# Sparse-attention projections: the row normalisation moved from VectorE to ScalarE (scale and shift form), ScalarE's program written out group by group

## The chip, the cores and the metric

One core of one Trainium2 chip runs the whole kernel. The metric is the device time of one execution in microseconds (us): the median of three runs of the kernel before is 2178.59 us (2174.86 to 2180.11).

## The reference, cut to what matters

The reference is a two-layer network on x of 2 batches x 2048 tokens x 128 features. In order: half a top-2 mixture of experts, a gated linear recurrence, again half a top-2 mixture, half an attention-and-MoE block, the sparse attention that this change touches, and the attention-and-MoE block again. Each takes a layer-normalised input and adds its result to x. For the sparse attention:

```python
def _layernorm(x, axis=-1, eps=1e-05):
    m = jnp.mean(x, axis=axis, keepdims=True)
    v = jnp.var(x, axis=axis, keepdims=True)
    return (x - m) / jnp.sqrt(v + eps)
...
        qkv = x @ w_qkv.T + b_qkv
        Q, K, V = jnp.split(qkv, 3, axis=-1)
        Q, K = (_rope(Q), _rope(K))
        iq = (x @ w_iq.T + b_iq).reshape(B, S, IDX_HEADS, IDX_DIM)
        ik = x @ w_ik.T + b_ik
        iw = x @ w_iw.T + b_iw
...
    x = x + _L1_attn_ref(_layernorm(x, axis=-1), L1_attn_w_qkv, ...)
```

The index queries and keys then choose 32 keys for each query, over which the attention runs.

## The kernel before, in words

`build` runs the layers one after the other. `sparse_attention` (L2220) first turns the row statistics of all 32 tiles of 128 tokens into `mean` and `rstd` (128x32 each), and then, for each of the two batches, runs `attention_project` (L2238) and `attention_select`. Each of them is a block of its own: all engines meet at its end, and in the scope's exit GpSimd clears the semaphores of the block one by one (L57).

`attention_project` handles 16 tiles in four groups (u = 0 to 3) of 512 tokens; h = u mod 2 names the half of each double buffer. For each group:

- VectorE normalises the rows, x minus mean times rstd, four instructions of 128x128 (`normalize`, L2293 to L2298), into `zs`.
- TensorE transposes them into PSUM (`transpose`, L2395 to L2400, bank `p_x`).
- ScalarE copies that twice (`copies`, L2439 to L2444): `zg` and the rounded high part `zh`. VectorE subtracts the high part from the bank for the low part `zl` (`low`, L2300).
- TensorE computes the values (L2415) and the head weights (L2419) from `zg`, and then nine products, four for the queries, keys and their swapped halves (`p_qk`) and five for the index queries and the index key (`p_i`), in turn: qk0, i0, qk1, i1, qk2, i2, qk3, i3, i4. Each is three matmuls of 128x512 (L2405 to L2407), as the weights and the input are split in high and low parts.
- ScalarE keeps each index product with its bias (`keep_index`, L2446 to L2450), and VectorE writes its low part (`queries_low` L2327, `keys_low` L2333). VectorE also adds biases to values and head weights (`keep_values`, L2304), multiplies the four rotary products with cos and sin (`rotate`, L2312) and sums them to `qt` and `kt` (`sum_parts`, L2321, both inputs in SBUF).

The order on each engine is written out by hand in its `turn` (VectorE L2341 to L2357, ScalarE L2452 to L2458, TensorE L2409 to L2428). In turn u, TensorE transposes group u + 1 first; VectorE normalises group u + 2 after `sum_parts` for `kt` and ahead of the last two low parts; ScalarE makes the copies of group u + 1 between index products 1 and 2. So TensorE's next turn begins with a wait for VectorE's normalisation. The index bank has two halves: product i(n) waits until VectorE has written the low part of i(n-2) (L2427). At the head of the block, VectorE normalises groups 0 and 1, while ScalarE makes `w_high` from the weights (L2437, 128x1152), and GpSimd from that `w_low` (L2376), which the first of the nine products waits for (L2422). GpSimd then adds the output bias to the tiles of x of each group once it is normalised (L2380, two SBUF inputs), and in the first batch fills the tie-break table (L2383 to L2386). `in_turns` (L2273) runs each engine's program as a loop of one pass over two turns, and two more turns written out behind it.

Of the kernel before, what the change touches and what calls it, by code (L numbers as in the profile page):

```python
# [6 lines left out]
P = 128  # L7
# [4 lines left out]
ALU = mybir.AluOpType  # L12
ACT = mybir.ActivationFunctionType
# [4 lines left out]
TILES = TOK // P  # L18
TPG = 4
# [921 lines left out]
QUARTERS = SEQ // GROUP  # L941
BTILES = SEQ // P
# [11 lines left out]
def btiles(buf, b, i, t=0, n=TPG):  # L954

    return buf[:, bass.ds(TPG * i + (BTILES * b + t), n), :]


def bcol(buf, b, i, t):
    return buf[:, bass.ds(TPG * i + (BTILES * b + t), 1)]  # L960
# [1277 lines left out]
def attention_project(nc, tag, g, b, x, mean, rstd, qt, kt, v, iqt, ikt, iw):  # L2238

    w = g.w3  # L2240
    with Scope(nc, tag) as s:
        zs = s.sb("zs", [P, 2, TPG, D])
# [2 lines left out]

        w_high, w_low = (s.sb(n, [P, (4 + IH + 1) * P], F32R) for n in ("w_high", "w_low"))
        rot = s.sb("rot", [P, 2, 2, GROUP])
        p_x = s.ps("p_x", [P, 2, GROUP])
        p_qk = s.ps("p_qk", [P, 2, GROUP])
        p_i = s.ps("p_i", [P, 2, GROUP])  # L2250
# [2 lines left out]
        normalized = s.counter("normalized")  # L2253
        transposed = s.counter("transposed", 2)
        copied = s.counter("copied")
        w_high_kept, w_split = s.sem("w_high_kept"), s.sem("w_split")
        counted = s.sem("counted")
        high_kept = s.counter("high_kept")
        split = s.counter("split", 2)
        turned = s.counter("turned")  # L2260
# [10 lines left out]
        NI = IH + 1  # L2271

        def in_turns(eng, turn):  # L2273


            with eng.Fori(0, QUARTERS // 2 - 1) as i:
                for h in range(2):
                    turn(2 * i + h, h, 2)
            for h in range(2):
                turn(QUARTERS - 2 + h, h, 1 - h)  # L2280

        @block.vector
        def _(dve):
            if b == 0:
                dve.wait_ge(g.pack_in[3], 16)
            dve.sem_inc(rotated.sem, 2)
            dve.sem_inc(summed.sem, 2)
            dve.sem_inc(value_kept.sem, 1)
            dve.sem_inc(weight_kept.sem, 1)
            dve.sem_inc(low_kept.sem, 2)  # L2290
            dve.sem_inc(split.sem, 2)

            def normalize(u, h):  # L2293
                dve.wait_ge(transposed.sem, transposed.free(u))
                for t in range(TPG):
                    last = nc.vector.tensor_scalar(zs[:, h, t:t + 1, :], btiles(x, b, u, t, 1), bcol(mean, b, u, t),
                                                   bcol(rstd, b, u, t), ALU.subtract, ALU.mult)
                last.then_inc(normalized.sem, 1)  # L2298

            def low(u, h):  # L2300
                dve.wait_ge(high_kept.sem, high_kept.ready(u))
                nc.vector.tensor_tensor(zl[:, h, :], p_x[:, h, :], zh[:, h, :].bitcast(F32), ALU.subtract).then_inc(split.sem, 1)

            def keep_values(u):  # L2304
                dve.wait_ge(valued.sem, valued.ready(u))
                nc.vector.tensor_tensor(v[:, bass.ds(TPG * u, TPG), :], p_v[:, :].rearrange("p (t d) -> p t d", d=D),
                                        w["v_b"].unsqueeze(1).to_broadcast([P, TPG, D]), ALU.add).then_inc(value_kept.sem, 1)
                dve.wait_ge(weighed.sem, weighed.ready(u))
                nc.vector.tensor_tensor(iw[:, bass.ds(TPG * u, TPG), :], p_w[:, :].rearrange("p (t h) -> p t h", h=IH),
                                        w["iw_b"].unsqueeze(1).to_broadcast([P, TPG, IH]), ALU.add).then_inc(weight_kept.sem, 1)  # L2310

            def rotate(u, n):  # L2312
                m, part = divmod(n, 2)
                if part == 0:
                    dve.wait_ge(summed.sem, summed.free(2 * u + m))
                dve.wait_ge(turned.sem, turned.ready(4 * u + n))
                nc.vector.scalar_tensor_tensor(rot[:, m, part, :], p_qk[:, part, :], w["qk_b"][:, n:n + 1],
                                               (g.cos, g.sin)[part][:, bass.ds(GROUP * u, GROUP)], ALU.add, ALU.mult)\
                    .then_inc(rotated.sem, 1)

            def sum_parts(u, m, out):  # L2321

                dve.wait_ge(rotated.sem, rotated.ready(4 * u + 2 * m + 1))
                nc.vector.scalar_tensor_tensor(out[:, bass.ds(GROUP * u, GROUP)], rot[:, m, 0, :], -1.0 if m else 1.0, rot[:, m, 1, :],
                                               ALU.mult, ALU.subtract if m else ALU.add).then_inc(summed.sem, 1)

            def queries_low(u, h, n):  # L2327
                part = iqt[ID:P, n, bass.ds(GROUP * u, GROUP)]
                dve.wait_ge(index_kept.sem, index_kept.ready(NI * u + n))
                nc.vector.scalar_tensor_tensor(part, p_i[ID:P, (h + n) % 2, :], w["iqk_b"][ID:P, n:n + 1], part.bitcast(F32),  # L2330
                                               ALU.add, ALU.subtract).then_inc(low_kept.sem, 1)

            def keys_low(u, h):  # L2333
                high = ikt[:, 0, bass.ds(GROUP * u, GROUP)]

                dve.wait_ge(index_kept.sem, index_kept.ready(NI * u + IH))
                nc.vector.scalar_tensor_tensor(ikt[:, 1, bass.ds(GROUP * u, GROUP)], p_i[:, (h + IH) % 2, :],
                                               w["iqk_b"][:, IH:IH + 1], high.bitcast(F32), ALU.add, ALU.subtract)\
                    .then_inc(low_kept.sem, 1)

            def turn(u, h, ahead):  # L2341
                keep_values(u)
                rotate(u, 0)
                rotate(u, 1)
                queries_low(u, h, 0)
                sum_parts(u, 0, qt)
                rotate(u, 2)
                queries_low(u, h, 1)
                if ahead > 0:
                    low(u + 1, 1 - h)  # L2350
                rotate(u, 3)
                queries_low(u, h, 2)
                sum_parts(u, 1, kt)
                if ahead > 1:
                    normalize(u + 2, h)
                queries_low(u, h, 3)
                keys_low(u, h)  # L2357

            for h in range(2):
                normalize(h, h)  # L2360
            low(0, 0)
            dve.wait_ge(g.tables_in, 32)
            in_turns(dve, turn)

        @block.sync
# [67 lines left out]
        @block.scalar  # L2433
        def _(act):
            if b == 0:
                act.wait_ge(g.pack_in[3], 16)
            nc.scalar.activation(w_high[:, :], w["qk_iqk"], ACT.Copy).then_inc(w_high_kept, 1)  # L2437

            def copies(u, h):  # L2439
                act.wait_ge(transposed.sem, transposed.ready(u))  # L2440

                act.wait_ge(weighed.sem, weighed.free(u))
                nc.scalar.activation(zg[:, h, :], p_x[:, h, :], ACT.Copy).then_inc(copied.sem, 1)
                nc.scalar.activation(zh[:, h, :], p_x[:, h, :], ACT.Copy).then_inc(high_kept.sem, 1)  # L2444

            def keep_index(u, h, n):  # L2446
                part = bass.ds(GROUP * u, GROUP)
                out = ikt[:, 0, part] if n == IH else iqt[:, n, part]
                act.wait_ge(indexed.sem, indexed.ready(NI * u + n))
                nc.scalar.activation(out, p_i[:, (h + n) % 2, :], ACT.Identity, bias=w["iqk_b"][:, n:n + 1]).then_inc(index_kept.sem, 1)  # L2450

            def turn(u, h, ahead):  # L2452
                for n in range(2):
                    keep_index(u, h, n)
                if ahead > 0:
                    copies(u + 1, 1 - h)
                for n in range(2, NI):
                    keep_index(u, h, n)  # L2458

            copies(0, 0)  # L2460
            in_turns(act, turn)


def attention_select(nc, tag, g, b, x, qt, kt, v, iqt, ikt, iw):
# [591 lines left out]
```

## Time and profile before

| | |
|---|---|
| median of three runs | 2178.59 us (2174.86 to 2180.11) |
| the profiled execution | 2178.87 us |
| its span, first to last instruction | 2177.1 us |
| TensorE busy | 1566.5 us (72%) |
| VectorE busy | 1537.5 us (71%) |
| ScalarE busy | 1124.0 us (52%) |
| GpSimd busy | 934.2 us (43%) |
| mean granted TensorE clock | 0.864 |

The engines are PE (TensorE's matmuls), PEld (its weight loads), DVE (VectorE), ACT (ScalarE), POOL (GpSimd) and SP (the queue of the transfers). A share of busy time is a mean over stages that have different limits; the two projections take some 125 us of the span, and what the change is worth has to be read from the order of time in them. A granted clock of 1.0 is 2.4 GHz, 0.5 is 1.2 GHz.

### The profile page before, as it was taken

To read this page: it belongs to the slowest core of one execution; us is meant where nothing else is said; L and a number is where in the kernel's file an instruction comes from. 1 tells how busy PE (TensorE), PEld (TensorE's weight loads), DVE (VectorE), ACT (ScalarE), POOL (GpSimd) and SP (SyncE) were. 2 spreads that over 40 slices of the span, in tenths; PEclk is the share of its full clock that TensorE was granted. 3 is DMA by queue.
4 is the path that set the end of the run, shared out by engine and by line. 5 is a ranking of instruction groups with operands and counts; after the bars stand their busy time and mean duration, and the time that the engine had idled before them with its cause. 6 is when DMAs were issued, how large, how long until landed. Compare 5 with 4: busy or idle time off the path is not lost. (4 is left out here: it accounts for less than half of the span.)

```text
span 2177.1 us, 27252 instructions
## 1 busy us (share of the span) xinstructions
PE 1566.5 (72%) x6887; PEld 1095.8 (50%) x6887; DVE 1537.5 (71%) x3991; ACT 1124.0 (52%) x1695; POOL 934.2 (43%) x772
## 2 busy tenths in 40 slices
PE   3879964848765898376547888867678888877572
PEld 3357752324522676255335666545455666654551
DVE  6227858485631686576975999899649889986778
ACT  2416643553332565224534888856248888853254
POOL 1645870140046487211114776644127666632021
PEclk9979986979677899677868999988879999988586
DMA  7322325000011332200010000000000000000001
GB/s 283 121 80 69 101 72 240 1 0 0 1 33 45 98 100 70 84 1 1 0 39 1 1 0 0 0 0 0 0 0 1 0 0 0 0 1 1 1 0 39
DMA packets 39524, 80.76 MB, mean 37 GB/s; under 512 B 13328, under 2 KB 21520, under 8 KB 38800
## 3 DMA queue, kind: packets, MB, share of 16 engines
q1 hardware_dynamic: 29072, 56.61, 7.5%
q0 software_dynamic: 9216, 19.02, 2.7%
q10 hardware_dynamic: 1152, 4.19, 0.5%
q8 instruction: 30, 0.49, 0.1%
q14 instruction: 54, 0.44, 0.1%
HBM read 39.64 MB, written 40.14 MB: 37 GB/s over the span
## 5 line engine op out<-in xcount | busy, mean ns | idle before, releaser
L2613 PE MATMUL ea_p_s<-e_ikt,ea_iqs 128*128 128x512 f32 x1024 | 298.7, 436 | 33.2 <-ACT ea_relu L2691 25.5
L2691 ACT ACTIVATE ea_relu<-ea_p_s 128x1024 f32<-128x1024 f32 x256 | 249.9, 1031 | 90.5 <-PE ea_p_s L2613 90.2
L2556 POOL TENSOR_TENSOR ea_score<-ea_relu,ea_score 128x1024 f32<-128x1024 f32 x96 | 227.9, 2390 | 90.8 <-DVE ea_prob L2806 86.4
L2613 PEld LDWEIGHTS ea_p_s<-e_ikt,ea_iqs 128*128 128x128 f32 x1024 | 193.3, 196 | 117.3 <-issue 38.9
L2556 POOL TENSOR_TENSOR ea_score<-ea_relu,e_tiebreak 128x1024 f32<-128x1024 f32 x64 | 151.2, 2381 | 101.7 <-DVE ea_score L2767 93.5
L2789 DVE MAX8 ea_cand<-ea_score 128x8 f32<-128x64 f32 x1024 | 183.1, 263 | 7.7 <-DVE ea_score L2767 7.7
L2698 ACT ACTIVATE ea_relu<-ea_relu,ea_early_weights 128x1024 f32<-128x1024 f32 x160 | 181.0, 1160 | 5.8 <-POOL ea_early_weights L2542 5.8
L2767 DVE SCALAR_TENSOR_TENSOR ea_score<-ea_relu,e_iw,ea_score 128x1024 f32<-128x1024 f32 x96 | 125.4, 1360 | 59.7 <-POOL ea_score L2556 40.3
L2619 PE MATMUL ea_p_l<-e_kt,ea_qs 128*128 128x512 f32 x256 | 128.3, 608 | 12.8 <-DVE g_x L2852 12.8
L2627 PE MATMUL ea_p_l<-g_ident,ea_prob 128*128 128x128 f32 x512 | 71.3, 299 | 81.2 <-ACT ea_prob L2702 81.2
L2634 PE MATMUL ea_p_l<-ea_probt,e_v 128*128 128x128 f32 x1024 | 124.9, 281 | 6.8 <-ACT ea_probt L2709 6.8
L2634 PEld LDWEIGHTS ea_p_l<-ea_probt,e_v 128*128 128x128 f32 x1024 | 119.7, 196 | 13.1 <-ACT ea_probt L2709 13.1
L2627 PEld LDWEIGHTS ea_p_l<-g_ident,ea_prob 128*128 128x128 f32 x512 | 63.2, 155 | 96.8 <-ACT ea_prob L2702 96.8
L2702 ACT ACTIVATE ea_prob<-ea_prob,ea_least 128x2048 f32<-128x2048 f32 x32 | 64.1, 2003 | 60.1 <-DVEq L2835 60.1
L768 POOL DMA_INDIRECT y_rows<-ce_outs,ce_name x80 | 85.7, 1071 | 21.2 <-issue 21.2
L768 POOL DMA_INDIRECT y_rows<-ae_outs,ae_name x80 | 85.6, 1070 | 21.2 <-issue 21.2
L561 POOL DMA_INDIRECT x_slots<-cx_xn,c_slot x64 | 62.1, 970 | 48.4 <-issue 48.1
L561 POOL DMA_INDIRECT x_slots<-ax_xn,a_slot x64 | 61.7, 964 | 48.9 <-SPq L55 29.7
L2619 PEld LDWEIGHTS ea_p_l<-e_kt,ea_qs 128*128 128x128 f32 x256 | 44.7, 192 | 57.1 <-DVE g_x L2852 35.2
L2709 ACT ACTIVATE ea_probt<-ea_p_l 128x1024 f32<-128x1024 f32 x64 | 62.6, 1023 | 16.6 <-PE ea_p_l L2627 13.3
L2536 POOL CAST ea_iqs<-e_iqt 128x256 fp32r (+1 forms) x32 | 29.3, 916 | 87.6 <-issue 51.0
L366 ACT ACTIVATE ce_hid<-ce_p_h,ce_bias 128x512 f32<-128x512 f32 (+1 forms) x96 | 57.2, 618 | 13.9 <-PE ce_p_h L334 12.6
(710 smaller groups left out, 4183.7 us busy)
## 6 DMA issues: line engine op xcount, KB each, us to landing
x_slots<-early_zeros SPq DMA_DIRECT2D x16, 650.0 KB, 7.5
y_rows<-early_zeros SPq DMA_DIRECT2D x16, 512.0 KB, 11.4
ae_rows<-x_slots SPq DMA_DIRECT2D x8, 650.0 KB, 5.3
ce_rows<-x_slots SPq DMA_DIRECT2D x8, 650.0 KB, 5.4
ae_weights<-w_top SPq DMA_DIRECT2D x16, 256.0 KB, 3.0
ce_weights<-w_top SPq DMA_DIRECT2D x16, 256.0 KB, 2.8
g_x<-x SPq DMA_DIRECT2D x4, 512.0 KB, 6.0
af_w1t<-w1t_top SPq DMA_DIRECT2D x1, 2048.0 KB, 8.9
```

Of the source, the lines that this page charges most:

```text
L561: pool.indirect_dma_start(g.x_slots, bass.IndirectOffsetOnAxis(ap=slot[:, k, t:t + 1], axis=0), xn[:, t, :], None).then_inc(scattered[t // ...
L768: pool.indirect_dma_start(g.y_rows, bass.IndirectOffsetOnAxis(ap=name[:, at:at + 1], axis=0), outs[:, at, :], None).then_inc(sent, 16)
L2556: nc.gpsimd.tensor_tensor(part, relu[:, k, :], part if k >= HALVES else tiebreak[:, side(k)], ALU.add)\
L2613: last = nc.tensor.matmul(p_s[:, k % 2, c * GROUP:(c + 1) * GROUP], iqs[:, h, :], ikt[:, part, at:at + GROUP], start=(part == 0), stop=(pa ...
L2619: last = nc.tensor.matmul(p_l[:, c * GROUP:(c + 1) * GROUP], qs[:, :], kt[:, c * GROUP:(c + 1) * GROUP], start=True, stop=True)
L2627: last = nc.tensor.transpose(p_l[:, k * P:(k + 1) * P], prob[:, k * P:(k + 1) * P], g.ident)
L2634: last = nc.tensor.matmul(p_l[:, 0:P], v[:, k, :], probt[:, k * P:(k + 1) * P], start=(k == 0), stop=(k == N - 1))
L2691: nc.scalar.activation(relu[:, k, :], p_s[:, k % 2, :], ACT.Relu).then_inc(rectified.sem, 1)
L2698: nc.scalar.activation(relu[:, k, :], relu[:, k, :], ACT.Copy, scale=early_weights[:, h:h + 1]).then_inc(weighed.sem, 1)
L2702: nc.scalar.activation(prob[:, :], prob[:, :], ACT.Exp, bias=least[:, :], scale=-1.0, accum_out=total[:, :]).then_inc(exped.sem, 1)
L2767: nc.vector.scalar_tensor_tensor(part, relu[:, k, :], weight(n, k // HALVES), part, ALU.mult, ALU.add)\
L2789: last = nc.vector.max(cand[:, k, :], score[:, par, :].rearrange("p (j k) -> p k j", k=SPANS)[:, k, :])
```

## The change

In `attention_project` VectorE's `normalize` goes. VectorE computes instead, once for each batch and for all 32 columns, `shift` = -mean x rstd (one instruction of 128x32), with a new semaphore `shift_ready`. ScalarE gets a `normalize` of its own, four activations of 128x128 with scale `rstd` and bias `shift`, each of which is one column. Its program is written out for the four groups without a loop, so that the columns are constants. ScalarE's order is now: wait for `shift_ready`; normalise groups 0 and 1; make `w_high`; copies of group 0; and in turn u: keep index products 0 and 1, copies of u + 1, keep index product 2, normalise u + 2, keep index products 3 and 4.

```diff
+        shift = s.sb("shift", [P, TILES])
...
+        shift_ready = s.sem("shift_ready")
...
-            def normalize(u, h):
-                dve.wait_ge(transposed.sem, transposed.free(u))
-                for t in range(TPG):
-                    last = nc.vector.tensor_scalar(zs[:, h, t:t + 1, :], btiles(x, b, u, t, 1), bcol(mean, b, u, t),
-                                                   bcol(rstd, b, u, t), ALU.subtract, ALU.mult)
-                last.then_inc(normalized.sem, 1)
-
...
                 sum_parts(u, 1, kt)
-                if ahead > 1:
-                    normalize(u + 2, h)
                 queries_low(u, h, 3)
                 keys_low(u, h)
 
-            for h in range(2):
-                normalize(h, h)
+            nc.vector.scalar_tensor_tensor(shift[:, :], mean[:, :], -1.0, rstd[:, :], ALU.mult, ALU.mult).then_inc(shift_ready, 1)
             low(0, 0)
...
-            nc.scalar.activation(w_high[:, :], w["qk_iqk"], ACT.Copy).then_inc(w_high_kept, 1)
+
+            def normalize(u, h):
+                act.wait_ge(transposed.sem, transposed.free(u))
+                for t in range(TPG):
+                    col = b * BTILES + TPG * u + t
+                    last = nc.scalar.activation(zs[:, h, t, :], x[:, col, :], ACT.Identity, bias=shift[:, col:col + 1],
+                                                scale=rstd[:, col:col + 1])
+                last.then_inc(normalized.sem, 1)
...
-            def turn(u, h, ahead):
+            act.wait_ge(shift_ready, 1)
+            for h in range(2):
+                normalize(h, h)
+            nc.scalar.activation(w_high[:, :], w["qk_iqk"], ACT.Copy).then_inc(w_high_kept, 1)
+            copies(0, 0)
+            for u in range(QUARTERS):
+                h = u % 2
                 for n in range(2):
                     keep_index(u, h, n)
-                if ahead > 0:
+                if u + 1 < QUARTERS:
                     copies(u + 1, 1 - h)
-                for n in range(2, NI):
+                keep_index(u, h, 2)
+                if u + 2 < QUARTERS:
+                    normalize(u + 2, h)
+                for n in range(3, NI):
                     keep_index(u, h, n)
-
-            copies(0, 0)
-            in_turns(act, turn)
```

## Rows read from the trace of the kernel before

**Rows 1.** Stretches, both projections: us, busy of each engine (instructions), clock, DMA share, GB/s
```profile
1108.20:1171.00 62.80, 47.56 (x188) 36.22 (x188) 45.80 (x72) 18.84 (x29) 14.16 (x7) 0.78 0.09 34
1546.90:1608.70 61.80, 45.98 (x188) 34.85 (x188) 45.79 (x72) 18.93 (x29) 6.98 (x5) 0.83 0.00 1
```

**Rows 2.** Order of time, second batch, turn 0 to turn 1: start, us, engine, line
```profile
1561.33 0.69 ACT L2450 ACTIVATE e_iqt<-ep_p_i,g_pack 128x512 fp32r<-128x512 f32 x1 [0.25 <-PE ep_p_i L2407]
...
1563.62 0.69 ACT L2450 ACTIVATE e_iqt<-ep_p_i,g_pack 128x512 fp32r<-128x512 f32 x1 [1.60 <-PE ep_p_i L2407]
...
1564.80 0.50 PE L2405 MATMUL ep_p_i<-ep_zh,ep_w_high 128*128 128x512 f32 x1 [1.21 <-DVE e_iqt L2330]
...
1565.37 0.39 PE L2407 MATMUL ep_p_i<-ep_zh,ep_w_low 128*128 128x512 f32 x1
1565.38 1.11 DVE L2296 TENSOR_SCALAR ep_zs<-g_x,e_mean,e_rstd 128x128 f32<-128x128 f32 x4
...
1566.55 0.66 PE L2399 MATMUL ep_p_x<-g_ident,ep_zs 128*128 128x128 f32 x4 [0.79 <-DVE ep_zs L2296]
...
1568.13 0.69 DVE L2306 TENSOR_TENSOR e_v<-ep_p_v,g_pack 128x512 f32<-128x512 f32 x1
...
1569.80 0.75 DVE L2317 SCALAR_TENSOR_TENSOR ep_rot<-ep_p_qk,g_pack,e_cos 128x512 f32<-128x512 f32 x1 [0.70 <-PE ep_p_qk L2407]
```

**Rows 3.** Groups of instructions, ScalarE with scale and bias columns: busy us, mean ns, idle before
```profile
L1667 ACT ACTIVATE d_z<-d_z,df_shift,df_rstd 128x128 f32<-128x128 f32 x32 | 12.4, 480 | 1.3 <-DVE df_shift L1619 1.3
```

**Rows 4.** Order of time, first batch, turn 0 to turn 1, TensorE
```profile
1129.16 0.63 PE L2407 MATMUL ep_p_i<-ep_zh,ep_w_low 128*128 128x512 f32 x1
...
1130.29 1.12 PE L2399 MATMUL ep_p_x<-g_ident,ep_zs 128*128 128x128 f32 x4 [0.50 <-DVE ep_zs L2296]
```

**Rows 5.** Order of time, head of the second batch's block
```profile
1546.88 1.16 ACT L2437 ACTIVATE ep_w_high<-g_pack 128x1152 fp32r<-128x1152 f32 x1 [1.31 <-PEq L55]
1547.47 5.23 DVE L2296 TENSOR_SCALAR ep_zs<-g_x,e_mean,e_rstd 128x128 f32<-128x128 f32 x8 [0.89 <-PEq L2392]
...
1548.66 2.65 POOL L2376 TENSOR_TENSOR ep_w_low<-g_pack,ep_w_high 128x1152 fp32r<-128x1152 f32 x1 [33.16 <-ACT ep_w_high L2437]
...
1553.45 1.83 PEld L2415 LDWEIGHTS ep_p_v<-g_pack,ep_zg 128*128 128x128 f32 x8
...
1556.32 0.19 PEld L2405 LDWEIGHTS ep_p_qk<-ep_zh,ep_w_high 128*128 128x128 f32 x1
```

**Rows 6.** The line of VectorE's normalisation: duration ns min/median/max, first and last start
```profile
L2296 DVE TENSOR_SCALAR ep_zs<-g_x,e_mean,e_rstd x32: 333/340/2641, 1108.8 to 1578.5; 128x128 f32<-128x128 f32 x32
```

**Rows 7.** Order of time, head of the first batch's block
```profile
1108.80 5.30 DVE L2296 TENSOR_SCALAR ep_zs<-g_x,e_mean,e_rstd 128x128 f32<-128x128 f32 x8 [1.13 <-PEq L2392]
...
1114.86 1.83 PEld L2415 LDWEIGHTS ep_p_v<-g_pack,ep_zg 128*128 128x128 f32 x8
...
1118.27 0.33 PEld L2405 LDWEIGHTS ep_p_qk<-ep_zh,ep_w_high 128*128 128x128 f32 x1
```

**Rows 8.** Transfers, first batch's block: KB each, median us to landing
```profile
e_sin<-sin SPq DMA_DIRECT2D x1, 1024.0 KB, 7.1
```

**Rows 9.** A VectorE line with two large SBUF inputs, in the selection: min/median/max ns
```profile
L2767 DVE SCALAR_TENSOR_TENSOR ea_score<-ea_relu,e_iw,ea_score x96: 1271/1285/3323, 1190.5 to 1936.4; 128x1024 f32<-128x1024 f32 x96
```

**Rows 10.** Order of time, first batch, turn 1 to turn 2
```profile
1141.93 0.50 PE L2405 MATMUL ep_p_i<-ep_zh,ep_w_high 128*128 128x512 f32 x1 [1.20 <-DVE e_iqt L2330]
...
1149.60 0.75 DVE L2317 SCALAR_TENSOR_TENSOR ep_rot<-ep_p_qk,g_pack,e_cos 128x512 f32<-128x512 f32 x1 [1.38 <-PE ep_p_qk L2407]
```

**Rows 11.** Stretches with a low granted clock, columns as in rows 1
```profile
1142.50:1152.90 10.40, 9.67 (x34) 8.16 (x33) 5.03 (x12) 1.38 (x2) 8.26 (x3) 0.51 0.00 0
...
1579.00:1588.00 9.00, 9.00 (x35) 7.57 (x35) 4.32 (x7) 1.32 (x3) 1.09 (x1) 0.62 0.01 2
...
1593.00:1600.00 7.00, 7.00 (x26) 6.21 (x26) 3.53 (x6) 0.72 (x2) 0.00 (x0) 0.52 0.00 0
```

## The prediction

> **What bounds the kernel now.** I read the stretches first: the two projections take 62.8 and 61.8 us of the 2177.1 us span, and in each no engine is full: TensorE is busy for 47.56 and 45.98 us, VectorE for 45.8 in both, ScalarE for 18.8 and 18.9 [rows 1]. So no share of busy time gives the answer; it lies in who waits for whom. The reader is to see that ScalarE has 43 us to spare in each.
>
> Next the order of time in one turn of the second batch [rows 2]. In its middle VectorE works without a pause and TensorE waits for it before each index product, the last time 1.21 us before i4 at 1564.80. At the end of the turn this inverts. The third matmul of i4 starts at 1565.37. At full clock matmuls of this width start 0.23 us apart (the weights load beside them), so TensorE could begin the next group's transposes at 1565.60. They start at 1566.55, released by VectorE's normalisation (1565.38, 1.11 us). Then come values, weights and the first product, and VectorE's first rotation starts at 1569.80 as soon as that product is there. The path through a turn is thus: low part of i2, i4, normalisation, transposes, values, weights, product, rotation. The normalisation adds to it what it ends later than i4.
>
> **Turns.** Removed from VectorE: two times four instructions in each batch behind the head. TensorE's transposes can then follow i4 directly, if ScalarE is in time. ScalarE keeps i2 until 1562.02, and then stands idle for 1.60 us until i3 comes at 1563.62 [rows 2]. Into this gap go the four activations. The same form stands in the layer before: 32 activations of 128x128 with scale and bias columns kept ScalarE busy for 12.4 us, so 0.39 us each in a row, though one alone lasts 0.48 [rows 3]. Four take 1.63 us (3 x 0.39 + 0.48), and end at 1563.65. The rows of group u + 2 are normalised 1.95 us before TensorE could take them (1565.60), and i3 is kept 0.03 us later, which VectorE doesn't notice, as it reaches that low part only after the sum at about 1565.4. The transposes come 1566.55 - 1565.60 = 0.95 us earlier. In the first batch's turn 0 the clock was low: matmuls start 0.43 apart, so 1129.16 + 0.43 = 1129.59 against 1130.29, a gain of 0.70 [rows 4]. The remaining two of the four such turns have the pattern of rows 2. Sum: 0.70 + 3 x 0.95 = 3.55 us. The last turn change of each batch has no normalisation, and gains nothing.
>
> What is late next? TensorE's own values, weights and product, up to the rotation. VectorE would be the bound only if it came late to that rotation: the last sum ends at about 1565.4, two low parts follow (the second waits for ScalarE to keep i4, until 1566.5), so it is free at 1567.25; the value bias (0.69) then stands where it was released at 1568.13 less 0.95, and the rotation is due at 1568.85. It has some 0.7 us in hand.
>
> **The head.** Before, VectorE normalised both groups in 5.23 us [rows 5]. Eight at the median of 340 ns would be 2.7 us: one of them took 2641 ns [rows 6], beside GpSimd's 2.65 us subtraction for the low weights. This made the second group's transposes late, which stand ahead of the values on TensorE (weight load of the values at 1553.45). After: VectorE computes the shift at 1547.47 at the latest, for at most 0.34 us (a normalise of four times its width) and nothing at the least; I take 0.2, as it is short. ScalarE starts at 1547.7, its eight activations take 3.2 us (1550.9), the high weights 1.16 of which 0.1 overlaps (1551.95), the first copy at most the 0.69 of a kept index product of this width (1552.6). The values start at 1552.6 instead of 1553.45: 0.85 us gained. In the first batch the same from 1108.80: shift to 1109.0, 1112.2, 1113.25, 1113.95 against 1114.86 [rows 7], 0.9 gained. GpSimd's subtraction has a new place, behind the eight activations: 1551.95 plus 0 to 0.6 us (in rows 5 it began 0.62 after the high weights were there) plus 2.65 is 1554.6 to 1555.2; the first product is due at 1556.32 - 0.85 = 1555.47. Cover 0.3 us or more, in the first batch over 1 us. If it is gone, the loss is what it ends later. The cos and sin tables, whose transfers start with the block and land within 7.1 us [rows 8], are in at about 1116, when VectorE wants to start its first turn: cost nothing, at most 0.3.
>
> If activations did not overlap (0.48 each), a head would be 0.7 us longer, and keeps 0.2. That is the other end: heads together 0.3 to 1.8 us gained, and I take 1.75, by the overlapping run of the same form.
>
> **Small edits.** ScalarE's loop is written out: its passes were two turns plus two turns written out, so the count of instructions stays, and ScalarE waits for TensorE where the loop turned; 0. One semaphore more for GpSimd to clear at each block's end: 0 to 0.05 us each, taken as 0.1 in all. GpSimd's bias additions follow the normalisation and come 2 to 3 us earlier; nothing waits for them.
>
> One effect of these I weigh against a row. A VectorE line with two large SBUF inputs lasts 1285 ns at the median and 3323 at most [rows 9], and in the selection GpSimd adds beside it. `sum_parts` for `kt` has two such inputs, and GpSimd's bias addition of 1.09 us will now start about 1563.8, up to 1564.9, while that sum starts at about 1564.7 (the 0.69 of such an instruction ahead of the normalisation at 1565.38): it may wait 0.1 us, and has room. The Trainium skill (SBUF — State Buffer, on the shared port pair) says that a VectorE instruction with two SBUF inputs and one of GpSimd that reads SBUF exclude each other for the whole instruction. By that rule a late bias addition could cost the sum the whole 1.09 us in four turns, of which the 0.7 in hand covers most: the sum would be 1.6 us worse at most.
>
> **Sum.** 3.55 + 0.85 + 0.9 - 0.1 = 5.2 us. The profiled execution took 2178.87 us (1.8 around its span) and would take 2173.7; the median lies 0.28 lower, and 2178.59 - 5.2 is 2173.4, so I predict 2173.4 us.
>
> **Rivals.** *Clock lost or won* is the largest unknown. TensorE ran at the low level (0.51 to 0.62 of 2.4 GHz) in three long stretches of the two projections [rows 11], each beginning right after the sparse end of a turn, with its waits. What one costs: from i4 to the first rotation 7.67 us in a low one (1141.93 to 1149.60) [rows 10], 5.00 in one at full clock (1564.80 to 1569.80) [rows 2]: 2.7 us.
>
> Better: the wait before the transposes (0.79 us) goes, so the sparse end is shorter, and two of the three stretches may stay high: 5.4 us more, 2168.0 us. For it speaks that each fall followed such waits; against it, that the waits for the low parts, the 1.21 us before i4 among them, all stay. The Trainium skill (TensorE: Matmul & The Clock Gate, Part 1) says that activity releases the throttle and idleness restores it, which points this way.
>
> Slower: the turn changes are now at other times, and the places that ran at full clock (second batch turn 0 to 1, first batch turn 2 to 3, the second head's products, taken at the same price) fall low. Three at 2.7 us are 8.1, less 5.2: 2.9 us slower, 2181.5. It decides if two or more of them fall and none of the present ones rises. For it: first and second batch differ in where they fall, so chance rules. Against: there is more work and less idleness in every stretch.
>
> *Heads gain nothing*: ScalarE's longer chain (activations, high weights, GpSimd's subtraction) ends as late as the old one. Then 3.45 are left: 2175.1.
>
> *The change doesn't do what it says*: ScalarE normalises too late, and TensorE waits for it instead. It would need activations of over 0.8 us; rows 3 exclude it nearly.
>
> **Numbers.** Forecast 0.51, clock better 0.25, clock worse 0.11, heads nothing 0.12, no effect 0.01 (2178.6). Of a median this measurement tells about 0.3%, here 6.5 us, from no change. Faster by more than that (below 2172.1): all of the better clock, and 0.15 of the forecast's own case, in which one low stretch goes: 0.40. Slower (over 2185.1) needs the worse clock on more places than I name: 0.03. Within: 0.57. The range reaches from the better clock's 2168.0 less 0.5 to 2179.0, which takes in one or two lost stretches over the forecast (5.4 us), and leaves out half of the worse clock's case and a tail of the better one.
>
> **What would show it.** In the profile after: ScalarE's four activations begin right behind the kept i2 and last about 1.63 us; transposes follow i4 with no idle time that a normalisation ended; VectorE's low part of i3 follows the sum directly; a turn at full clock lasts 11.4 instead of 12.4 us (1566.55 to the next transposes). Heads: values' weight load 4.9 us after the first activation of the block, GpSimd's subtraction over before the first product. Wrong would be: idle time of TensorE ended by the subtraction, a VectorE sum of over 0.8 us, a projection longer than 62 us at the same clock, or any change outside both.

## The result, and the profile after

The changed kernel takes 2167.4 us (median of 5 runs, 2162.6 to 2170.94) beside 2177.06 us of the kernel before: the ratio is 0.9953, with a 95% interval of 0.9934 to 0.9971. That is 9.7 us by the medians, where 5.2 were forecast, and 0.1 us below the stated range. Its profiled execution took 2170.94 us, 1.8 us more than this span:

```profile
span 2169.1 us, 27252 instructions
PE 1563.3 (72%) x6887; PEld 1094.8 (50%) x6887; DVE 1522.3 (70%) x3961; ACT 1135.3 (52%) x1727; POOL 932.7 (43%) x772
```

VectorE has 30 instructions fewer (32 normalisations less two shifts), ScalarE 32 more. First the turn, the place of [rows 2] and [rows 4]. This is the order of time in the first batch, turn 0 to turn 1:

```profile
1126.51 0.69 ACT L2449 ACTIVATE e_iqt<-ep_p_i,g_pack 128x512 fp32r<-128x512 f32 x1
1127.09 1.64 ACT L2434 ACTIVATE ep_zs<-g_x,ep_shift,e_rstd 128x128 f32<-128x128 f32 x4
1128.82 0.69 ACT L2449 ACTIVATE e_iqt<-ep_p_i,g_pack 128x512 fp32r<-128x512 f32 x1
...
1128.91 1.09 POOL L2372 TENSOR_TENSOR g_x<-g_x,g_pack 128x512 f32 x1 [8.32 <-ACT ep_zs L2434]
...
1129.95 0.69 DVE L2319 SCALAR_TENSOR_TENSOR e_kt<-ep_rot 128x512 f32<-128x512 f32 x1
1129.97 0.50 PE L2397 MATMUL ep_p_i<-ep_zh,ep_w_high 128*128 128x512 f32 x1 [1.19 <-DVE e_iqt L2325]
...
1130.55 0.39 PE L2399 MATMUL ep_p_i<-ep_zh,ep_w_low 128*128 128x512 f32 x1
...
1130.68 0.76 DVE L2325 SCALAR_TENSOR_TENSOR e_iqt<-ep_p_i,g_pack,e_iqt 64x512 fp32r<-64x512 f32 x1
1130.78 0.60 PE L2391 MATMUL ep_p_x<-g_ident,ep_zs 128*128 128x128 f32 x4
...
1133.97 0.75 DVE L2312 SCALAR_TENSOR_TENSOR ep_rot<-ep_p_qk,g_pack,e_cos 128x512 f32<-128x512 f32 x1 [0.70 <-PE ep_p_qk L2399]
```

The turn stands where the prediction put it. The four activations take 1.64 us between keeping i2 and i3. The transposes (1130.78) come 0.23 us after i4's third matmul, with no idle time before them. From i4 to the first rotation it is 4.00 us (1129.97 to 1133.97), where the comparable turn of [rows 2] had 5.00: 1.00 less, where 0.95 was forecast. VectorE's sum for `kt`, which the prediction weighed against GpSimd's bias addition, took 0.69 us in all eight turns, as before. The list of TensorE's waits in this block (us in all, times, the longest) knows the transposes only twice, at the head; the longest, 43.0 us, began ahead of the block:

```profile
PE ep_p_x L2391 <- ACT ep_zs L2434: 43.5, 2, 43.0
PE ep_p_i L2397 <- DVE e_iqt L2325: 7.6, 11, 1.2
PE ep_p_v L2407 <- ACT ep_zg L2442: 0.4, 1, 0.4
```

The head, in the order of time of the second batch ([rows 5] before):

```profile
1546.40 0.19 DVE L2352 SCALAR_TENSOR_TENSOR ep_shift<-e_mean,e_rstd 128x32 f32<-128x32 f32 x1 [0.90 <-PEq L55]
1546.63 3.19 ACT L2434 ACTIVATE ep_zs<-g_x,ep_shift,e_rstd 128x128 f32<-128x128 f32 x8 [2.12 <-DVE ep_shift L2352]
...
1549.72 1.15 ACT L2454 ACTIVATE ep_w_high<-g_pack 128x1152 fp32r<-128x1152 f32 x1
...
1550.78 0.57 ACT L2442 ACTIVATE ep_zg<-ep_p_x 128x512 f32<-128x512 f32 x1
1550.95 2.63 POOL L2368 TENSOR_TENSOR ep_w_low<-g_pack,ep_w_high 128x1152 fp32r<-128x1152 f32 x1 [36.06 <-ACT ep_w_high L2454]
...
1551.40 2.08 PE L2407 MATMUL ep_p_v<-g_pack,ep_zg 128*128 128x128 f32 x8 [0.42 <-ACT ep_zg L2442]
...
1553.27 1.71 PE L2411 MATMUL ep_p_w<-g_pack,ep_zg 128*128 128x4 f32 x8
...
1554.84 0.77 PE L2397 MATMUL ep_p_qk<-ep_zh,ep_w_high 128*128 128x512 f32 x1
```

The chain of the head is as forecast too: 4.8 us from the first activation to the values. But look at what follows. From the values' matmuls to the first product it is 3.44 us (1551.40 to 1554.84), at the low clock (that product's matmul of 128x512 takes 0.77 us). Before, it was 2.68 us, as the clock had risen on the way:

```profile
1553.67 1.92 PE L2415 MATMUL ep_p_v<-g_pack,ep_zg 128*128 128x128 f32 x8
...
1556.35 0.49 PE L2405 MATMUL ep_p_qk<-ep_zh,ep_w_high 128*128 128x512 f32 x1
```

So of the 1.2 us that the values came earlier behind the selection's end, 0.45 are left at the first product.

**Where the 9.7 us come from.** I cut every profile at the same five points: ScalarE's root of the statistics (S, at 1106.38 us in the kernel before), GpSimd's first cast of each selection, the end of the last write to x of the first selection, and the root of the next layer's statistics behind the second. S to the first cast is projection 1; from the end of the first selection to the second cast is projection 2. The stretches of the changed kernel, with columns as in [rows 1]:

```profile
1108.80:1172.00 63.20, 47.15 (x188) 35.92 (x188) 39.64 (x61) 25.17 (x46) 14.07 (x7) 0.80 0.09 34
1545.51:1605.35 59.84, 44.76 (x188) 34.16 (x188) 38.63 (x57) 24.95 (x45) 6.91 (x6) 0.86 0.00 1
sum 123.04, PE 91.92 PEld 70.08 DVE 78.26 ACT 50.12 POOL 20.99; mean PE 45.96 PEld 35.04 DVE 39.13 ACT 25.06 POOL 10.49
```

Before, the same stretches are 66.22 and 64.14 us (at 0.78 and 0.84). So the projections give 7.3 us, and the two selections behind them 0.5 and 0.8 (373.97 to 373.51, and 360.89 to 360.06), though no line of theirs changed: 8.6 of the 9.7 us. The stretch ahead of S is code that no kernel here changes; it took 1101.7 to 1113.0 us in the fourteen profiles of this study, and the last layer 203.0 to 205.5. Most of what sets two profiles apart lies there. The projections by contrast repeat: the changed kernel's second profile gives 63.19 and 59.81. So they are read from profiles to some tenths, and the medians only to a few us.

The fourth column below is the time within the two projections in which the granted clock was at its low level, 1.2 GHz, by the profiler's records of the clock. (A projection of 66.22 us at a mean clock of 0.78 was low for some 29 us.)

| kernel | projection 1 + 2, us | sum | at the low clock, us | median of this / of before beside it | ratio, 95% |
|---|---|---|---|---|---|
| before | 66.22 + 64.14 | 130.4 | 50.3 | | |
| after | 63.20 + 59.84 | 123.0 | 42.6 | 2167.4 / 2177.06 | 0.9953 (0.9934 to 0.9971) |
| e1 after again | 63.19 + 59.81 | 123.0 | 42.7 | 2166.3 / 2175.59 | 0.9957 (0.9943 to 0.9970) |
| e2 turns only | 62.29 + 60.16 | 122.5 | 39.5 | 2169.69 / 2175.59 | 0.9974 (0.9962 to 0.9985) |
| e3 head only | 66.86 + 64.21 | 131.1 | 53.3 | 2179.08 / 2175.59 | 1.0015 (1.0003 to 1.0027) |
| e4 written out only | 66.07 + 64.11 | 130.2 | 50.2 | 2175.01 / 2175.59 | 0.9997 (0.9986 to 1.0008) |
| e5 before, waits filled | 61.62 + 57.97 | 119.6 | 22.6 | 2166.12 / 2177.08 | 0.9956 (0.9941 to 0.9971) |
| e6 after, waits filled | 58.46 + 56.94 | 115.4 | 25.4 | 2161.32 / 2177.08 | 0.9931 (0.9916 to 0.9946) |
| e9 GpSimd held back | 62.68 + 59.26 | 121.9 | 39.5 | 2168.6 / 2177.08 | 0.9966 (0.9953 to 0.9979) |
| e10 turns, GpSimd held | 59.22 + 55.73 | 115.0 | 29.4 | 2163.77 / 2177.08 | 0.9943 (0.9927 to 0.9960) |
| e7 high weights first | 58.36 + 59.82 | 118.2 | 34.4 | 2166.31 / 2178.54 | 0.9951 (0.9934 to 0.9968) |
| e8 activations twice | 61.80 + 58.46 | 120.3 | 36.7 | 2165.58 / 2178.54 | 0.9949 (0.9933 to 0.9965) |
| e11 e10, waits filled | 56.05 + 55.50 | 111.6 | 22.4 | 2163.64 / 2178.54 | 0.9936 (0.9919 to 0.9953) |
| e12 one wait filled | 66.75 + 63.37 | 130.1 | 49.8 | 2178.69 / 2178.54 | 1.0004 (0.9990 to 1.0017) |

Two things can be read down the columns. Spare matmuls alone took 27.7 us of low clock and 10.8 us of time from the kernel before (e5), 17.2 and 7.6 us from the changed one (e6), and 7.0 and 3.4 us from e10 (e11): 0.4 to 0.5 us for each microsecond at the low clock. And the change took 7.7 us of low clock away, which at 0.4 is worth 3.1 us, an estimate.

### The profile page after: what moved, and what is told of

It reads as the page before. It is cut to its first block and busy times, and to the rows that moved or that the text cites. A ratio compares the mean times of both kernels' runs of the same rounds, so it can differ in the third digit from the quotient of the medians.

```text
span 2169.1 us, 27252 instructions
## 1 busy us (share of the span) xinstructions
PE 1563.3 (72%) x6887; PEld 1094.8 (50%) x6887; DVE 1522.3 (70%) x3961; ACT 1135.3 (52%) x1727; POOL 932.7 (43%) x772
## 5 line engine op out<-in xcount | busy, mean ns | idle before, releaser
L2541 POOL CAST ea_iqs<-e_iqt 128x256 fp32r (+1 forms) x32 | 29.4, 920 | 87.0 <-issue 51.1
L366 ACT ACTIVATE ae_hid<-ae_p_h,ae_bias 128x512 f32<-128x512 f32 (+1 forms) x96 | 57.0, 617 | 14.9 <-PE ae_p_h L334 13.3
```

## The experiments

**e1: the changed kernel again.** No edit.

> The changed kernel once more, for a second median and a second profile. Theory A (only the waits that the change removes count: about 0.95 us for each of four turns, about 1.1 us for each of two heads): 5 to 6 us less than before. Theory B (on top of that, low stretches of TensorE's clock are lost or shortened): 8 to 11 us less again, and in the profile both projections together shorter by 7 us or more. If the first median was off by the spread of the runs, this one comes out at 5 to 6.

9.3 us less, and the projections 7.4 us shorter: theory B's number, not A's. The first median was no accident.

**e2 and e3: one half of the move at a time.** Both start from the changed kernel and give VectorE its `normalize` back. e2 keeps the head on VectorE:

```diff
+            for h in range(2):
+                normalize(h, h)
             nc.vector.scalar_tensor_tensor(shift[:, :], mean[:, :], -1.0, rstd[:, :], ALU.mult, ALU.mult).then_inc(shift_ready, 1)
...
-            act.wait_ge(shift_ready, 1)
-            for h in range(2):
-                normalize(h, h)
             nc.scalar.activation(w_high[:, :], w["qk_iqk"], ACT.Copy).then_inc(w_high_kept, 1)
             copies(0, 0)
+            act.wait_ge(shift_ready, 1)
```

e3 keeps the turns there:

```diff
                 sum_parts(u, 1, kt)
+                if ahead > 1:
+                    normalize(u + 2, h)
...
-                keep_index(u, h, 2)
-                if u + 2 < QUARTERS:
-                    normalize(u + 2, h)
-                for n in range(3, NI):
+                for n in range(2, NI):
                     keep_index(u, h, n)
```

> Only the normalisations of groups 2 and 3 go to ScalarE; groups 0 and 1 are normalised on VectorE at the head as before. Theory A: 3.6 us less than before (four times the wait ahead of the transposes), the transposes right behind the last index product. Theory B: the turns carry the clock's gain too, 6 to 8 us less. In the profile of either: ScalarE's four activations fit the gap between keeping index products 2 and 3.

> Only the normalisations of groups 0 and 1 go to ScalarE; in the turns VectorE normalises as before. Theory A: 2.1 us less than before, the values starting 1.2 us earlier in each block. Theory B for the head alone: the clock rises later or earlier, so anything from 0 to 4 less. The waits ahead of the transposes in the turns stay at 0.5 to 0.8 us.

With before and after these make a square. In the projections the turns are worth 7.9 us with the old head (130.4 to 122.5) and 8.0 with the new (131.1 to 123.0). The new head costs 0.7 with the old turns and 0.6 with the new. In the projections the two halves add up, and the whole gain is the turns'. The whole kernel is not so tidy, as the selections, which no edit touches, change too: they are 1.0 us longer than before in e2, 2.4 in e3, and 1.3 shorter in the changed kernel. With them e2 should gain 6.9 us and e3 lose 3.1; the medians say 5.9 gained and 3.5 lost (1.0015, 1.0003 to 1.0027). So by the medians the new head costs 3.5 us with the old turns and gives 3.4 with the new (2169.69 to 2166.30, with intervals that overlap); what it is worth to the whole kernel is not settled. The loss in e3 is outside what either theory expected of it. Its first product did come earlier, by 1.06 us in the first batch (10.90 us behind S against 11.96) and 0.13 in the second (9.65 us behind the selection's end against 9.78), but it spent 3.0 us more at the low clock.

**e4: ScalarE's program written out, nothing else.**

```diff
-            def turn(u, h, ahead):
+            copies(0, 0)
+            for u in range(QUARTERS):
+                h = u % 2
                 for n in range(2):
                     keep_index(u, h, n)
-                if ahead > 0:
+                if u + 1 < QUARTERS:
                     copies(u + 1, 1 - h)
                 for n in range(2, NI):
                     keep_index(u, h, n)
-
-            copies(0, 0)
-            in_turns(act, turn)
```

> The kernel before with nothing but ScalarE's program written out for the four groups instead of the loop. Theory A: no difference (within 1.5 us), the two projections as long as before at the same clock. Rival C (the loop itself costs: its branches or the addresses from a register, on ScalarE's way to a kept index product): 2 to 4 us less, which would be the part of the gain that the removed waits don't explain.

No difference (0.9997, 0.9986 to 1.0008; projections 130.2). The loop was not what the change saved: theory C, that its branches or addresses cost time, falls.

**e5 and e6: TensorE's waits filled.** TensorE gets 1, 4 and 8 spare matmuls of 128x256 (3 instead of 8 in the last turn) ahead of its waits before i2, i3 and i4. They write into 256 columns by which the head weights' bank was widened, and which nobody reads. The same edit, put into before and into after:

```diff
+                    for _ in range((0, 0, 1, 4, 8 if ahead > 0 else 3)[n]):
+                        nc.tensor.matmul(p_w[:, TPG * IH:], w_high[:, 0:P], zh[:, h, 0:2 * P], start=True, stop=True)
                     pe.wait_ge(low_kept.sem, low_kept.free(NI * u + n))
```

> The kernel before, with TensorE given idle work in its waits: 1, 4 and 8 spare matmuls of 128x256 (3 ahead of the last wait of the last turn), into unused columns of the head weights' bank, ahead of the waits for the low parts in each turn. Nothing is freed and no wait removed. Theory B (the low stretches of the clock cost some 8 us in the two projections and come from TensorE's waits): the projections, 130.4 us together in the profile before (first and second, each to the start of the selection behind it), fall to 122 to 126, and the time by 4 to 8 us. Theory A (the clock is a side show): they get longer by up to 2 us, as fillers stand in the way.

> The changed kernel with the same spare matmuls. Theory B: its two projections, 123.0 us together in both of its profiles, fall to 117 to 120, as its own low stretches (five of them, mostly around a turn's end) go; 3 to 6 us less than the changed kernel. Theory A: 123 to 125.

The kernel before, with nothing but spare matmuls added, is 11 us faster; its projections are 10.8 us shorter. Its stretches, and below them those of the changed kernel with the same filling:

```profile
1106.06:1167.68 61.62, 47.44 (x235) 38.22 (x235) 47.20 (x76) 19.17 (x30) 14.16 (x8) 0.88 0.09 35
1541.76:1599.73 57.97, 45.05 (x235) 36.42 (x235) 45.63 (x73) 18.94 (x29) 6.97 (x6) 0.94 0.00 1
...
1105.99:1164.45 58.46, 47.78 (x235) 38.69 (x235) 39.37 (x61) 25.20 (x46) 14.12 (x7) 0.87 0.10 37
1538.37:1595.31 56.94, 47.41 (x235) 38.44 (x235) 38.44 (x57) 24.98 (x45) 6.93 (x6) 0.91 0.00 1
```

The granted clock of the kernel before rose from 0.78 and 0.84 to 0.88 and 0.94; all but 0.6 us of what is left of the low level lies in the first 16 us of each projection, the head and the first few products. Both kernels gained more than was expected (projections of 122 to 126 and 117 to 120 us). The normalisation's wait is still there, as long as before, in the second batch at the second turn:

```profile
1561.90 0.76 DVE L2330 SCALAR_TENSOR_TENSOR e_iqt<-ep_p_i,g_pack,e_iqt 64x512 fp32r<-64x512 f32 x1
1561.92 0.66 PE L2399 MATMUL ep_p_x<-g_ident,ep_zs 128*128 128x128 f32 x4 [0.79 <-DVE ep_zs L2296]
```

So the low stretches that the filling removes cost the kernel before 10.8 us (130.4 to 119.6), and the changed kernel 7.6 (123.0 to 115.4). Between the two filled kernels the change is worth 4.2 us in the projections (119.6 to 115.4) and 4.8 us by the medians. Where both run at full clock from end to end, from the third transposes of a batch to the fourth, a turn lasts 12.40 us in e5 and 11.37 in e6 (12.39 and 11.35 in the second batch): 1.03 us, where 0.95 was forecast. Four of them would be 4.1, close to the 4.2. The two batches share it unevenly, though: 3.2 us in the first and 1.0 in the second. The first product comes 1.05 us earlier in the first batch and 0.66 in the second, but in the second the next transposes come 0.05 later (20.21 against 20.16 us behind the selection's end), as the low clock of the head lasts 3.4 us longer there. The Trainium skill (TensorE: Matmul & The Clock Gate, Part 1) says that activity releases the throttle; these two runs agree (0.78 and 0.84 became 0.88 and 0.94).

**e9 and e10: the long instruction at VectorE's head.** One wait more on GpSimd, e9 in before, e10 in e2:

```diff
             pool.wait_ge(w_high_kept, 1)
+            pool.wait_ge(normalized.sem, normalized.ready(1))
             nc.gpsimd.tensor_tensor(w_low[:, :], w["qk_iqk"], w_high[:, :].bitcast(F32), ALU.subtract).then_inc(w_split, 1)
```

> The kernel before, with GpSimd's subtraction for the low weights held back until VectorE has normalised group 1. If the 2.64 us instruction of VectorE's head was GpSimd's doing, all eight are now 0.34 us and the eight together 2.7 instead of 5.2 us; the values' weight load comes 2 us earlier in the second batch, the first product then waits for the subtraction or comes 2 us earlier. By the removed wait 2 to 4 us less in all; by the measured head-only run (a head 1.1 us earlier at the first product gave nothing back, as the clock was low later) 0, between 2 less and 3 more. If the long instruction stays, GpSimd was not its cause.

> Turns only (groups 2 and 3 normalised on ScalarE) and GpSimd held back as in the run before: the cheaper head with the turns' gain. By waits alone 6 to 7 us less than before; if the clock falls well, 9 to 11 less, no worse than the changed kernel.

The line of the normalisation in e9, columns as in [rows 6]:

```profile
L2296 DVE TENSOR_SCALAR ep_zs<-g_x,e_mean,e_rstd x32: 336/341/346, 1108.1 to 1571.0; 128x128 f32<-128x128 f32 x32
```

And GpSimd's order of time in its second batch, the subtraction now released by VectorE:

```profile
1545.52 2.63 POOL L2377 TENSOR_TENSOR ep_w_low<-g_pack,ep_w_high 128x1152 fp32r<-128x1152 f32 x1 [34.10 <-DVE ep_zs L2296]
```

The longest of 32 is 346 ns instead of 2641. GpSimd's subtraction was the cause. The Trainium skill (SBUF — State Buffer, on the shared port pair) says that GpSimd and a VectorE instruction in a two-port mode exclude each other for a whole instruction; that fits a normalisation as long as the 2.65 us subtraction beside it. Held back, the subtraction still ends in time, the first product comes 3.1 and 3.3 us earlier, and the kernel before is 8.5 us faster with one line, where at most 4 were expected. With the turns it is 13.3 us faster. Part of the 8.5 is the clock again: 10.8 us less of the projections ran low. The pair e9 and e10 is a third measurement of the turns: 121.9 to 115.0, 7.0 us.

**e7: high weights first, in after.**

```diff
+            nc.scalar.activation(w_high[:, :], w["qk_iqk"], ACT.Copy).then_inc(w_high_kept, 1)
             act.wait_ge(shift_ready, 1)
             for h in range(2):
                 normalize(h, h)
-            nc.scalar.activation(w_high[:, :], w["qk_iqk"], ACT.Copy).then_inc(w_high_kept, 1)
```

> The changed kernel with ScalarE's high weights ahead of its eight activations instead of behind them: they fit where ScalarE waits for the shift (2.1 us in the second batch's head). The values start 0.7 to 1.0 us earlier than in the changed kernel in each batch. By the waits alone 1.5 to 2 us less than the changed kernel; by the clock (a head that was earlier gave nothing in the head-only run) between 3 more and 4 less.

The values start 0.45 and 0.38 us earlier than in after (7.01 against 7.46 behind S, 5.51 against 5.89 in the second batch), half of what was expected. The first batch's projection is 4.8 us shorter, the second's is the same (58.36 and 59.82). The clock tells them apart: the first was low for 17 us instead of 26, the second for 17 in both kernels. By its runs it is 12.2 us below before, which its interval doesn't tell from the changed kernel.

**e8: four spare activations ahead of the four.**

```diff
                 if u + 2 < QUARTERS:
+                    act.wait_ge(transposed.sem, transposed.free(u + 2))
+                    for t in range(TPG):
+                        col = b * BTILES + TPG * (u + 2) + t
+                        nc.scalar.activation(spare_zs[:, t, :], x[:, col, :], ACT.Identity, bias=shift[:, col:col + 1],
+                                             scale=rstd[:, col:col + 1])
                     normalize(u + 2, h)
```

> The changed kernel with four more activations (into a spare tile, nobody reads them) ahead of the four in each turn. If the 1.6 us gap and VectorE's 0.9 us in hand are what hides them, the four are at the end of 1.5 us more, the transposes still follow i4 (done 1.95 us ahead before), i3 is kept 1.5 us late, VectorE's low part of i3 waits for it some 0.7 us, and a turn is longer by 0 to 0.3 us: within 1.5 us of the changed kernel. If ScalarE's place was tight on the path, four times 1 to 1.5 us more.

VectorE's wait is the sign that ScalarE is now late, and it costs nothing:

```profile
1136.11 0.67 ACT L2450 ACTIVATE e_iqt<-ep_p_i,g_pack 128x512 fp32r<-128x512 f32 x1
...
1136.81 0.76 DVE L2326 SCALAR_TENSOR_TENSOR e_iqt<-ep_p_i,g_pack,e_iqt 64x512 fp32r<-64x512 f32 x1 [0.23 <-ACT e_iqt L2450]
1137.65 0.75 DVE L2333 SCALAR_TENSOR_TENSOR e_ikt<-ep_p_i,g_pack,e_ikt 128x512 fp32r<-128x512 f32 x1
```

VectorE stands for 0.23 us (0.7 were expected), and its next low part follows without a pause. The projections are no longer than in after but 2.7 us shorter, and nothing of that is work saved: 5.9 us less of them ran low, from a small shift in time.

**e11: e10 with the filling of e5.** The two edits above, no other.

> Turns only on ScalarE, GpSimd's subtraction held back, and TensorE's waits in the turns filled with spare matmuls: the three gains in one. Projections 59.22 and 55.73 us in the run without filling, here 56 and 53 or less; 17 to 20 us less than the kernel before, the fastest of all.

The projections are the shortest of all (111.6, 18.8 us less than before), the medians 14.9 us less, which can't be told from e6 (15.8) or e10 (13.3). The expectation of 17 to 20 us for the time is missed, and so is the second projection's 53 us (55.50): the clock was low for 10.2 us at its head, which is that of e10, where it was low for 3.4. Its profiled run spent 1113.0 us ahead of S, the longest of the fourteen.

**e12: only the removed wait filled, in before.** This was to show whether its idleness alone feeds the low stretches.

```diff
+                if (h, ahead) in ((1, 2), (0, 1)):
+                    for _ in range(5):
+                        nc.tensor.matmul(p_w[:, TPG * IH:], w_high[:, 0:P], w_high[:, P:3 * P], start=True, stop=True)
                 if ahead > 0:
                     transpose(u + 1, 1 - h)
```

> The kernel before with five spare matmuls of 128x256 ahead of TensorE's wait for the normalisation of groups 2 and 3, and nowhere else: the wait stays, and its idleness goes. Theory B1 (the change shortened the low stretches because it removed just this idleness): the projections get shorter by some 3 us, 127 to 128 together, the stretch behind turn 1 shorter than the 10.2 us of before. Theory B2 (the larger waits for the low parts decide, and the change only shifted the turns against the clock): within 1 us of 130.4, or either way.

130.1 us and 1.0004: nothing in all, as theory B2 has it. At the turn from 1 to 2 it did help (transposes to first product 2.93 and 2.20 us, where before had 4.18 and 3.59), and at the turn from 2 to 3 both batches now ran low, where before only one did. But the sum hides something more. These are the first 16 us of the second projection and the rest of it, in the kernel before and in e12 (columns as in [rows 1]):

```profile
1546.57:1562.57 16.00, 9.88 (x45) 7.89 (x45) 11.17 (x18) 5.29 (x8) 4.79 (x3) 0.79 0.00 1
1562.57:1610.71 48.14, 36.10 (x143) 26.96 (x143) 34.65 (x55) 13.65 (x21) 2.19 (x3) 0.85 0.00 1
...
1547.91:1563.91 16.00, 10.94 (x38) 9.38 (x39) 8.84 (x14) 3.17 (x5) 4.79 (x3) 0.57 0.01 1
1563.91:1611.28 47.37, 35.88 (x161) 26.73 (x159) 36.97 (x59) 15.66 (x25) 2.19 (x2) 0.93 0.00 0
```

Behind the head the clock is higher (0.85 to 0.93), and the low time of the turns of both batches falls from 27.7 to 20.6 us. In the head it is lower (0.79 to 0.57, 6.9 us more at the low level), though the edit puts nothing there: the instructions are those of the kernel before. The head of e2, the same but for the shift and 0.3 us later, is at 0.57 too; that of e4 is at 0.79. So where the low stretch of this head ends is not set by the head alone, and 6.9 us more of it are worth some 2.8 us of time, by the 0.4 us above. e12 therefore doesn't decide between B1 and B2.

## Why the prediction was wrong

**What held.** The turns: ScalarE's gap of 1.6 us takes the four activations (1.64), the transposes follow i4, VectorE has time in hand (in e8 four activations more make it stand for 0.23 us). A removed wait is worth 1.03 us at full clock (e5 against e6) against 0.95. The written-out loop is worth nothing (e4). The cover of GpSimd's new place was there: it ended at 1553.58, with the first product at 1554.84.

**What failed: the clock's term in the sum, taken as 0.** The prediction took 0 for what the change does to the low stretches, "the largest unknown", and gave their shortening a rival with 0.25. With the low stretches of the turns filled in both kernels the change gives 4.2 us in the projections (4.8 by the medians); measured were 7.3 in the projections. The other 3.1 are low stretches of TensorE's clock, which cost 10.8 us before and 7.6 after. The rival *better* had the sign right, and its 2168.0 us is within 1 us of the result, but this is luck in part: it held that two of three low stretches of the turns would go, worth 5.4 us. None went. Four of them, 28 us together, became four shorter ones, 17 us together, while the heads were low for 3 us more.

The gain of the turns itself is no lottery. The same move gave 7.9, 8.0 and 7.0 us with three different heads, each time 3 to 4 more than its waits, and each time with 10 to 11 us less at the low clock.

**The heads were mis-sized.** They were put at 1.75 us gained. At the first product 1.07 and 0.45 arrived, and at the projection's end the new head costs 0.6 to 0.7 us (the square of e2 and e3). The chain was as worked out. Left out was that TensorE's work at the head is now three short pieces with pauses of 0.42 us between them, and that the clock in the second batch rose later (before, it was high at the first product; after, it was low there). That the pauses are the reason is argued, not shown: e2 and e12 have long low stretches at the old head too.

**Outside the projections.** The prediction named any change there as a sign of being wrong. There is one: the selections are 1.3 us shorter, in both profiles of the changed kernel.

**What stays open.** Which feature of the shorter turn shortens the low stretches. Whether it is the idleness of the removed wait is not decided by e12. A turn shorter by 1 us also shifts every later turn, and e7 and e8 show that edits that shift the work by half a us or less shorten a projection by 1.4 to 4.8 us or leave it as it was. The selections' 1.3 us are unexplained: they repeat (373.51 and 373.53, 360.06 and 360.02), and e3 lengthened the first by 2.1, but no run isolates them. In e6 and e7 the second selection is shorter by another 1.4 us (358.61 and 358.70).

## What to carry to other kernels

A sum of removed waits is right for one clock only. Where TensorE waits often and shortly, first ask what the low stretches cost: fill the waits with spare matmuls once, and the difference is the price (here 10.8 us, more than the change itself brought). Then compare two filled kernels, and give the clock a term of its own. Look for an instruction whose longest is far over its median (2641 against 340 ns): here one wait on GpSimd was worth 8.5 us, where the rebuilt head lost 0.6 in the projections. And move work to an idle engine only where it ends on the path; the same four activations were worth 2 us a time in the turns, and in the projections less than nothing at the head.

## What the runs showed of the hardware

- Low stretches of the clock come without any long idle time: the longest wait of TensorE inside the turns is 1.2 us, and it stands beside three shorter ones. Spare matmuls in these waits kept the granted clock high through the turns, all but the first few us of the first (e5, e6).
- They repeat in two pairs of profiles, and not in others. One program gives the same projections to 0.03 us in two profiles (63.20 and 63.19, 59.84 and 59.81), and before and e4, the same but for a loop, differ by 0.15 and 0.03, though these blocks began 2.5 to 4 us apart. But the second projection's first 16 us, whose instructions up to the first product are the same in before, e4, e5 and e12, ran at a mean clock of 0.79 in the first three and at 0.57 in e12.
- A microsecond at the low clock cost these projections 0.4 to 0.5 us (three pairs with and without spare matmuls), not a whole one.
- ScalarE's activation with scale and bias columns lasts 0.48 us, in a row 0.40 each (3.19 for eight), wherever it runs: as in [rows 3].
